# Householder steps: leading entry and squared norm from the bf16 pieces of the column, and another order of the steps

### What does this kernel compute?

```python
def _L2_gnn_ref(features, A, W1, b1, W2, b2):
    deg = jnp.sum(A, axis=0) + jnp.sum(A, axis=1) - jnp.diagonal(A)
    d_inv_sqrt = jnp.where(deg > 0, jax.lax.rsqrt(deg), 0.0)
    L = jnp.diag(deg) - A
    L_norm = d_inv_sqrt[:, None] * L * d_inv_sqrt[None, :]
    _, U = jnp.linalg.eigh(L_norm)
    agg = jnp.einsum('mn,bnd->bmd', U.T, features)
    ...
x = x + _L2_gnn_ref(h, adj, ...)
```

### What was edited?

In block rows 2 and 3 (r from 256) the leading entry comes from three bf16 matrix products of a unit column with the pieces of `XR`, and VectorE reads it from `upd`; `leading_again` falls away there. In block row 3 the squared norm comes from nine bf16 products of the pieces with one another, in place of ScalarE's square and the f32 product. From r = 256 VectorE reads the squared norm from `redb`, behind ScalarE's root, which signals `na` itself. In every step VectorE's list is reordered, and the next column waits for `xgn` in all block rows. The diff leaves out changes of indentation alone (a dropped `if j:`) and the name of the new semaphore `al`.

```diff
         XR = sb('XR', [P, 4, 3])
         XH = XR[:].bitcast(BF16)
+        unit = ident[:].bitcast(BF16)
         prodc = sb('prodc', [P, 4, 65])
         prodg = sb('prodg', [P, 4, 64])
...
                             in1=y[:, c].unsqueeze(2).broadcast_to([P, NB, 2]), op0=ALU.mult,
                             op1=ALU.subtract).then_inc(S['v'], 1)
+                def lead(r):
+                    return NA[:, r, 1:2] if r<256 else upd[:, 1, 0:1]
                 def sign(r):
-                    v.wait_ge(S['na'], r)
-                    v.tensor_scalar(sig1[:, 1:2], NA[:, r, 1:2], 0.0, -0.5, ALU.is_ge, ALU.add).then_inc(S['sgn'], 1)
+                    v.wait_ge(S['na'] if r<256 else S['al'], r if r<256 else r-255)
+                    v.tensor_scalar(sig1[:, 1:2], lead(r), 0.0, -0.5, ALU.is_ge, ALU.add).then_inc(S['sgn'], 1)
                 def twice_lead(r):
                     v.wait_ge(S['sgn'], r)
-                    v.tensor_scalar(pad[:, 0:1], NA[:, r, 1:2], sig1[:, 1:2], 4.0, ALU.mult,
+                    v.tensor_scalar(pad[:, 0:1], lead(r), sig1[:, 1:2], 4.0, ALU.mult,
                             ALU.mult).then_inc(S['pad'], 1)
                 def signed_norms(r):
+                    if r<256:
                     v.wait_ge(S['sgn'], r)
-                    v.tensor_scalar(sigs[:, 0:2], sig1[:], NA[:, r, 0:1], 1e-30, ALU.mult, ALU.add).then_inc(S['sigs'], 1)
+                        square = NA[:, r, 0:1]
+                    else:
+                        v.wait_ge(S['na'], r)
+                        square = redb[:, 0:1]
+                    v.tensor_scalar(sigs[:, 0:2], sig1[:], square, 1e-30, ALU.mult, ALU.add).then_inc(S['sigs'], 1)
                 def half_root(r):
                     v.wait_ge(S['pad'], r)
...
                     v.reciprocal(rcp[:], sigs[:, 1:3]).then_inc(S['rcp'], 1)
                 def refined(r):
-                    v.wait_ge(S['root'], r)
+                    v.wait_ge(S['rcp'], r)
                     v.scalar_tensor_tensor(out=sn[:], in0=sigs[:, 0:2], scalar=rcp[:, 1:2], in1=root[:], op0=ALU.mult,
                             op1=ALU.add).then_inc(S['sn'], 1)
...
                     c = slice(kb, 4)
                     j = r-first(r//PW)
-                    if kb==2:
-                        v.wait_ge(S['zn'], r)
-                    elif kb:
+                    if j:
                         v.wait_ge(S['xgn'], r)
                     v.wait_ge(S['redc'], r)
...
                     return r-1-r//PW
                 def step_0(r, kb, j):
-                    if j:
                         gather_g(r, kb, j)
                         sum_gather(r, j, kb)
...
                     signed_norms(r)
                     twice_lead(r)
-                    reciprocals(r)
                     half_root(r)
-                    if j:
+                    reciprocals(r)
                         prod_g(r, kb, j)
                     refined(r)
-                    if j:
                         sum_g(r, kb, j)
                     inverses(r)
-                    vector_u(r, kb)
                     matvec_sum(r, kb, j)
+                    vector_u(r, kb)
                     factor(r)
-                    if j:
                         corrected(r, kb)
-                    scaled_x(r, kb)
-                    if j:
                         prod_c(r, kb, j)
                     dot_uz(r, kb, j)
-                    if j:
                         sum_c(r, kb, j)
                     scaled_z(r, kb)
                     vector_y(r, kb, j)
+                    scaled_x(r, kb)
                     half_yu(r, kb)
                 def step_1(r, kb, j):
-                    if j:
                         gather_g(r, kb, j)
                         sum_gather(r, j, kb)
...
                     twice_lead(r)
                     signed_norms(r)
-                    reciprocals(r)
                     half_root(r)
-                    if j:
+                    reciprocals(r)
                         prod_g(r, kb, j)
                     refined(r)
-                    if j:
                         sum_g(r, kb, j)
                     matvec_sum(r, kb, j)
-                    inverses(r)
                     vector_u(r, kb)
-                    if j:
                         corrected(r, kb)
-                    factor(r)
-                    if j:
+                    inverses(r)
                         prod_c(r, kb, j)
                     dot_uz(r, kb, j)
-                    if j:
+                    factor(r)
                         sum_c(r, kb, j)
                     scaled_z(r, kb)
...
                     half_yu(r, kb)
                 def step_2(r, kb, j):
-                    if j:
                         gather_g(r, kb, j)
-                        sum_gather(r, j, kb)
                     sign(r)
+                    sum_gather(r, j, kb)
                     twice_lead(r)
                     signed_norms(r)
-                    reciprocals(r)
                     half_root(r)
+                    reciprocals(r)
                     matvec_sum(r, kb, j)
-                    if j:
-                        prod_g(r, kb, j)
                     refined(r)
-                    if j:
+                    prod_g(r, kb, j)
+                    inverses(r)
                         sum_g(r, kb, j)
                     vector_u(r, kb)
-                    if j:
                         corrected(r, kb)
                         prod_c(r, kb, j)
-                    inverses(r)
                     dot_uz(r, kb, j)
                     factor(r)
-                    if j:
                         sum_c(r, kb, j)
-                    scaled_x(r, kb)
-                    vector_y(r, kb, j)
                     scaled_z(r, kb)
+                    vector_y(r, kb, j)
+                    scaled_x(r, kb)
                     half_yu(r, kb)
                 def step_3(r, kb, j):
                     sign(r)
+                    twice_lead(r)
                     matvec_sum(r, kb, j)
                     signed_norms(r)
-                    twice_lead(r)
-                    reciprocals(r)
-                    if j:
-                        prod_g(r, kb, j)
                     half_root(r)
-                    if j:
+                    prod_g(r, kb, j)
+                    reciprocals(r)
                         sum_g(r, kb, j)
-                        prod_c(r, kb, j)
                     refined(r)
-                    if j:
                         corrected(r, kb)
+                    prod_c(r, kb, j)
                     vector_u(r, kb)
                     inverses(r)
                     dot_uz(r, kb, j)
                     factor(r)
-                    if j:
                         sum_c(r, kb, j)
                     scaled_z(r, kb)
...
                 def reflector(r, kb):
                     sign(r)
-                    signed_norms(r)
                     twice_lead(r)
-                    reciprocals(r)
+                    signed_norms(r)
                     half_root(r)
+                    reciprocals(r)
                     refined(r)
                     inverses(r)
...
                         split_first(r+1, kb)
                         v.wait_ge(S['ug'], r)
+                        if r+1<256:
                         leading_again(r+1, (r+1)//P)
                         split_second(r+1, kb)
...
                 def norm(r, kb, j):
                     c = slice(kb, 4)
+                    if kb<3:
                     a.wait_ge(S['x'], r)
                     a.activation(sqa[:, c], XR[:, c, 0], ACT.Square, accum_out=red[:, 0:1]).then_inc(S['sq'], 1)
...
                         a.copy(prodc[:, c, 2*j], A[:, c, r]).then_inc(S['ac'], 1)
                     a.wait_ge(S['red'], r)
+                    if r<256:
                     a.activation(sigs[:, 2:3], redb[:, 0:1], ACT.Sqrt)
                     a.copy(NA[:, r, :], redb[:, 0:2]).then_inc(S['na'], 1)
+                    else:
+                        a.activation(sigs[:, 2:3], redb[:, 0:1], ACT.Sqrt).then_inc(S['na'], 1)
+                        a.wait_ge(S['sigs'], r)
+                        a.copy(NA[:, r, 0:1], sigs[:, 0:1])
                 def step(r, kb, j):
                     c = slice(kb, 4)
...
                 def pcount(r):
                     return r-1-r//PW
+                def leading(r):
+                    b = r//P
+                    q = 2*(r%P)+1
+                    t.wait_ge(S['xs'], r)
+                    for k in (1, 3, 5):
+                        mm = t.matmul(upd[:, 1, 0:1], unit[:, q:q+1].broadcast_to([P, P]), XH[:, b, k:k+1], start=k==1,
+                                stop=k==5)
+                    mm.then_inc(S['al'], 1)
+                def square(r):
+                    for i, k in ((5, 5), (5, 3), (3, 5), (5, 1), (3, 3), (1, 5), (3, 1), (1, 3), (1, 1)):
```

(139 more changed lines are left out.)

### What did one profiled run look like?

One profiled execution on the slowest core, in us unless ns is written; L12 is line 12 of the kernel. 1 busy time (PEld: TensorE's weight loads), 2 busy tenths in 40 slices (PEclk: granted clock), 3 DMA queues, 4 the chain that ended last, 5 costly groups with the idle time before them and its releaser, 6 DMA issues. The chain is left out here.

```text
span 4316.2 us, 76873 instructions
## 1 busy us (share of the span) xinstructions
PE 3274.1 (76%) x22412; PEld 2424.0 (56%) x22412; DVE 3344.9 (77%) x21713; ACT 1761.6 (41%) x6955; POOL 99.7 (2%) x185
## 2 busy tenths in 40 slices
PE   5787887777777777766666778778768418999997
PEld 5776776676676666666655445444434404555554
DVE  8898988888898888977777888898889983333332
ACT  2333343333333333333333546555547302444443
POOL 0000000000000000000000000000000000100010
PEclk5555555555555555555555889889879759999999
DMA  3000000000000000000000000000000000000000
GB/s 102 2 2 2 2 2 2 2 2 2 2 2 1 1 1 1 1 1 1 1 1 1 1 1 1 1 1 1 1 1 1 1 20 1 5 5 10 5 5 10
DMA packets 15166, 22.12 MB, mean 5 GB/s; under 512 B 621, under 2 KB 10394, under 8 KB 14234
## 3 DMA queue, kind: packets, MB, share of 16 engines
q1 hardware_dynamic: 14746, 17.20, 1.3%
HBM read 10.90 MB, written 6.29 MB: 4 GB/s over the span
## 5 line engine op out<-in xcount | busy, mean ns | idle before, releaser
L1262 PE MATMUL hh_redc<-hh_rc,g_ones 128*128 128x1 f32 x1020 | 299.0, 362 | 374.8 <-DVE hh_rc L885 374.8
L1231 PEld LDWEIGHTS hh_yps<-hh_XR,g_ag 128*128 128x128 bf16 x11469 | 509.6, 116 | 60.2 <-issue 58.2
L1180 ACT ACTIVATE hh_ry<-hh_z,g_ident 128x1 f32<-128x1 f32 x510 | 150.2, 294 | 871.4 <-DVE hh_z L876 844.5
L1262 PEld LDWEIGHTS hh_redc<-hh_rc,g_ones 128*128 128x128 f32 x1020 | 255.4, 311 | 442.9 <-DVE hh_rc L885 442.9
L1231 PE MATMUL hh_yps<-hh_XR,g_ag 128*128 128x3 bf16 x11469 | 417.8, 167 | 45.9 <-issue 44.0
L1265 PE MATMUL hh_upd<-hh_ry,g_ones 128*128 128x2 f32 x1020 | 284.3, 348 | 99.2 <-DVE hh_ry L897 80.5
L616 PE MATMUL p_gate<-p_hs,g_wihT 128*128 128x256 f32 (+2 forms) x624 | 319.7, 620 | 16.2 <-DVE p_hh L473 9.1
L1265 PEld LDWEIGHTS hh_upd<-hh_ry,g_ones 128*128 128x128 f32 x1020 | 255.4, 311 | 127.5 <-issue 127.0
L532 ACT ACTIVATE p_ga<-p_gate,g_bl 128x256 f32<-128x256 f32 (+2 forms) x312 | 175.5, 564 | 333.0 <-PE p_gate L618 226.4
L1690 DVE TENSOR_TENSOR g_YT<-ew_C,ew_PR 128x56 f32<-128x56 f32 x1280 | 277.0, 216 | 41.7
L1227 PE MATMUL hh_redb<-hh_red,g_ones 128*128 128x2 f32 x1022 | 285.2, 349 | 31.5 <-ACT hh_sqa L1162 7.1
(11 more groups left out here) (478 smaller groups left out, 7789.9 us busy)
## 6 DMA issues: line engine op xcount, KB each, us to landing
out_dram<-p_ob SPq DMA_DIRECT2D x16, 256.0 KB, 2.4
g_V<-in_adj_dram SPq DMA_DIRECT2D x1, 1024.0 KB, 5.7
lstm_weights<-g_wihT SPq DMA_DIRECT2D x1, 1024.0 KB, 4.0
lstm_weights<-g_whhT SPq DMA_DIRECT2D x1, 1024.0 KB, 6.0
g_wihT<-lstm_weights SPq DMA_DIRECT2D x1, 1024.0 KB, 4.7
g_whhT<-lstm_weights SPq DMA_DIRECT2D x1, 1024.0 KB, 6.8
g_w<-in_L_gnn_W_dram SPq DMA_DIRECT2D x1, 512.0 KB
su_w<-in_L_gnn_W_dram SPq DMA_DIRECT2D x2, 128.0 KB
```

The costliest lines, as they stand in the source:

```text
L1231: mm = t.matmul(yps[:, 3*mb:3*mb+3], Ab[:, k, nb, mb*P:(mb+1)*P], XH[:, nb, 1::2], start=(nb==kb and k==0), stop=(nb==3 and k==2))
L1262: t.matmul(redc[:, j:j+1], ones[:], rc[:], start=True, stop=True).then_inc(S['redc'], 1)
```

### How long did it take before?

| | |
|---|---|
| time, median of 3 runs (lowest, highest) | 4314.94 us (4314.36, 4319.4) |
| the profiled execution's own time, its span | 4317.93 us, 4316.2 us |
| busy: PE, PEld, DVE, ACT, POOL | 76%, 56%, 77%, 41%, 2% |
| TensorE clock granted up to about 2200 us | 0.50 (behind 2400 us about 0.9) |
| steps of the reduction | from about 100 us to about 2350 us |
| time from one column to the next, kb = 0, 1, 2, 3 | 4.51, 4.18, 4.29, 4.00 us |

### What was predicted before the run?

Each step was taken as bound by whichever of TensorE's and VectorE's lists reaches the dot last; block rows 3 to 0 gave -13.6, +4, -8.7 and nothing, summed as -18 us, so 4297 us, between 4280 and 4319.

### Did it help?

Change in run time: -1.8%.

The changed kernel took 4237.22 us (median; 4235.89 to 4237.93) against 4315.89 us for the kernel before on the same chip: a ratio of 0.9816, 95% interval 0.9804 to 0.9829, 79 us less.

The account below looks back on a forecast made before the run.

Parts of the forecast that it names:

- Block row 3, predicted -13.6 us: Block row 3: sign starts some 0.4 us earlier, panel sums become the limit, dot about 0.11 us earlier, times 124 steps.
- the panel sums leave TensorE about 0.1 us later: Block row 3: twelve new products replace one f32 pair; the panel sums end about 0.1 us later and become the limit.
- the price of the small products: TensorE's list: three such loads took 0.34 us in block row 3; three products cost about 0.26 us in block row 2.
- Block row 2, predicted +4 us: Block row 2: three products cost about 0.26 us, 0.20 us idle takes most, the inverse's move the rest; +0.03 us put.
- Block row 1, predicted -8.7 us: Block row 1: the factor moves behind the dot, where VectorE waits anyway; -0.07 us in 124 steps.
- Block row 0, predicted nothing: Block row 0: scaled column moves behind the dot, but TensorE's row product holds the product in front of it; no gain.
- The way to the other side: Block rows 2 and 3: new products hold TensorE up 0.2 us beyond its gaps, block row 1 gains nothing; slower 0.13.

### Why was the prediction too small?

**The main cause.** Block rows 2 and 3 make 63 of the 80 us gained. There VectorE's scalar chain, from the sign of the column's leading entry to the product with the panel sums (`prod_g`), held each step: the chain could not start before ScalarE had copied the entry, and TensorE's finished panel sums (`grb`) lay waiting for it. The timeline of the kernel before, in a step of block row 3 (column at 2102.39 us):

```profile
2103.59 0.67 PE L1257 MATMUL hh_grb<-hh_PNL,hh_XR 128*128 128x62 f32 x2
...
2104.47 0.20 DVE L850 TENSOR_TENSOR hh_prodg<-hh_PNL,hh_grb 128x62 f32<-128x62 f32 x1
```

The sums are there at 2104.26 us and lie for 0.21 us. Over all steps of block row 3 the median of this gap was 0.27 us; after the change it is 0.04 us. The bf16 products bring the leading entry in 0.5 us sooner, and the new order lets sign and its product run in that time; then the panel sums are taken almost as soon as they are there. For block row 3 a run shows it: with sign alone made to wait until ScalarE's root in block rows 2 and 3, and everything else as changed, the sums of block row 3 ended just as early, lay for 0.34 us (median), and 37.6 of the 39.3 us were lost. (That kernel as a whole was no faster than the one before, with a ratio of 1.0009, as in block row 2 the new order also made TensorE wait behind the late sign.) For block row 2 no run holds the entry alone apart: with the new pieces under VectorE's old order the product there started 2.25 us behind the column in place of 2.40 (medians), which fits the same cause. The other parts count too. Under that old order block row 3 gained 18.4 us in place of 39.3 and block row 2 14.7 in place of 24.0; the new order without the pieces made them 7.6 and 11.0 us longer. With ScalarE's square and the f32 product for the squared norm put back in block row 3, 23.7 of its 39.3 us were lost.

**Block row 3, predicted -13.6 us, measured -39.3 us.** The prediction let VectorE start early and saw TensorE's panel sums as the next limit. That was right: they hold the step now, as nine added small products lengthened it by 0.24 us. What failed is the step "the panel sums leave TensorE about 0.1 us later". They end 1.775 us behind the column against 1.813 before (medians), so 0.04 us *earlier*, and VectorE's product with them starts at 1.81 in place of 2.08 us. The mis-sized term is the price of the small products. I took it from a row of three loads with 0.34 us, in which the first load stands under the f32 pair ahead of it. In the changed kernel three loads of that form take 0.16 us; from start to start of the next group the three products take 0.10 us and the nine 0.24 us (medians), so 0.34 us for twelve, where the f32 pair before had occupied about 0.42 us (0.698 to 1.114 us behind the column). In the step that I had read the dot of u and z (`dot_uz`), on which the next column hangs, came 0.26 us earlier in place of 0.11, and the 0.14 us by which the sums beat the forecast are nearly all of the difference. The rest comes from earlier steps of the panels, where the sums had lain longer: the median step is 0.31 us shorter. I also counted the reciprocals as done ahead of that product; in the new list they stand behind it, and the root ahead. The Trainium skill ("FP8 and Floating Point Precision", TensorE Precision Notes) states that a true FP32 product takes four passes through the array. The price here is more than fourfold: the f32 pair with two columns occupied TensorE as long as some fifteen of the bf16 products with one column (0.42 / 0.027); no run shows what it is made of.

**Block row 2, predicted +4 us, measured -24.0 us.** The prediction put the gain of the early entry at nothing here and counted only what the three products cost TensorE, 0.26 us less 0.20 us of idle time. Both failed. The three products took 0.10 us, and the panel sums end only 0.06 us later (2.158 to 2.214 us, medians). And I judged by a step at the end of a panel, where the product began 0.04 us behind the sums and TensorE looked like the limit. At a panel's start the same kernel looks otherwise; this is the timeline of the kernel before, third step of a panel of block row 2:

```profile
1587.47 0.16 DVE L846 TENSOR_REDUCE hh_gs<-hh_gp 128x4 f32<-128x8 f32 x1
...
1587.72 0.57 PE L1254 MATMUL hh_grb<-hh_gs,g_ones 128*128 128x4 f32 x2
1587.83 0.15 DVE L802 TENSOR_SCALAR hh_sig<-hh_NA 128x1 f32<-128x1 f32 x1 [0.20 <-ACT hh_NA L1171]
...
1588.68 0.15 DVE L850 TENSOR_TENSOR hh_prodg<-hh_PNL,hh_grb 128x8 f32<-128x8 f32 x1
```

The sums are there at 1588.29 us and are taken 0.39 us later, behind sign, norms, reciprocals and root. The median of this gap was 0.38, 0.29, 0.18 and 0.06 us in the four quarters of a panel: the sums take longer as the panel grows, and the scalar chain does not, with the product at 2.40 us behind the column in all four. After the change the gap is 0.04 to 0.09 us in all of them, and the steps are on average 0.23, 0.20, 0.17 and 0.15 us shorter. Even the step at the panel's end that I had read gained 0.14 us up to the dot, where I had forecast +0.03. Before the change it had (column at 1701.43 us):

```profile
1702.48 0.28 DVE L841 TENSOR_TENSOR hh_gp<-hh_PNL,hh_XR 128x120 f32<-128x120 f32 x1
...
1703.85 0.28 DVE L850 TENSOR_TENSOR hh_prodg<-hh_PNL,hh_grb 128x120 f32<-128x120 f32 x1
```

VectorE's gather (the first row), whose sums TensorE adds up to the panel sums, starts 1.05 us behind the column there and 0.99 us after the change, and the panel sums start 0.06 us sooner with it, as the last product of the step before, on which they depend, starts 0.13 us behind the column in place of 0.19. From VectorE's product with the panel sums to the dot it took 0.97 us before and 0.89 after: that list became shorter by 0.08 us, where I had given it about 0.03.

**Block row 1, predicted -8.7 us, measured -13.6 us.** The order alone does this: with it and nothing else, block row 1 takes 580.4 us, as in the changed kernel (580.6). The predicted part, the factor moved behind the dot, is there: from the product with the panel sums to the dot it takes 0.06 to 0.07 us less in every quarter of a panel. The prediction left out the other part, the half root moved ahead of the reciprocals. These two parts were not run one by one. The timeline of a step of block row 1 in the kernel before:

```profile
1203.60 0.22 DVE L809 TENSOR_SCALAR hh_sigs<-hh_sig,hh_NA 128x2 f32<-128x2 f32 x1
...
1203.85 0.17 DVE L816 RECIPROCAL hh_rcp<-hh_sigs 128x2 f32<-128x2 f32 x1
1203.94 0.20 DVE L812 SCALAR_TENSOR_TENSOR hh_root<-hh_sig,hh_sigs,hh_pad 128x2 f32<-128x2 f32 x1
...
1204.05 0.22 DVE L850 TENSOR_TENSOR hh_prodg<-hh_PNL,hh_grb 128x66 f32<-128x66 f32 x1
```

And in the changed kernel:

```profile
1189.64 0.22 DVE L817 TENSOR_SCALAR hh_sigs<-hh_sig,hh_NA 128x2 f32<-128x2 f32 x1
1189.77 0.21 DVE L820 SCALAR_TENSOR_TENSOR hh_root<-hh_sig,hh_sigs,hh_pad 128x2 f32<-128x2 f32 x1
1189.90 0.16 DVE L824 RECIPROCAL hh_rcp<-hh_sigs 128x2 f32<-128x2 f32 x1
1190.01 0.23 DVE L858 TENSOR_TENSOR hh_prodg<-hh_PNL,hh_grb 128x66 f32<-128x66 f32 x1
```

The reciprocals read what the norms write and start 0.25 us behind them either way. The root does not, starts 0.13 us behind them, and fills that hole; the product follows the norms after 0.37 us in place of 0.45 us. The Trainium skill ("VectorE: DVE Perf Modes", The DRAIN you can't avoid) says that a next operation which is not held may start before the pipe of the one ahead has emptied; these rows agree, 0.13 us behind an operation of 0.22 us. This part pays in the first half of a panel alone; in the second the product starts 0.04 us behind TensorE's sums, and no sooner behind the column than before.

**Block row 0, predicted nothing, measured -3.0 us.** The sum is near by luck, as it is made of two parts that I did not see: steps in the first quarter of the panels grew by 0.09 us, those in the last shrank by 0.16 us. The first has the size that the next column's wait for the scaled column gave there when it alone was added to the kernel before (0.08 us). For the second, the prediction said that moving the scaled column behind the dot gains nothing, as TensorE's row product holds the product in front of the dot, with 0.04 us between them in the step read. That failed in the second half of the panels. This is the kernel before, near the end of a panel:

```profile
671.54 0.65 PE L1237 MATMUL hh_upd<-hh_PNL,g_ident 128*128 128x52 f32 x2
672.41 0.36 DVE L859 TENSOR_TENSOR hh_prodc<-hh_PNL,hh_upd 128x208 f32<-128x208 f32 x1
```

Here 0.22 us lie between them. The medians were 0.04, 0.04, 0.13 and 0.23 us in the four quarters of a panel, and 0.04 us in all of them after the change, with the order alone too: VectorE's list held these steps, and the scaled column is the one operation that left it ahead of the product (that move was not run by itself).

**The way to the other side** that the prediction named, with 4335 us, was new products that hold up TensorE's list in block rows 2 and 3. The hold-up is there, but small: the panel sums end 0.06 us later in block row 2 and no later in block row 3. The price was also too low by its own terms, as the 0.2 us that it took in 248 steps are 50 us, and block row 1 without its gain would have made it about 4355 us.

### What carries over to other kernels?

Where two strands join, read in the trace how long the finished strand lies waiting, and read it at the start, the middle and the end of a loop whose operands grow: in block rows 0 and 2 one sample named a limit that held only in a part of each panel. An operand that arrives earlier gives its full gain only if the engine's list lets its user run then (18.4 in place of 39.3 us in block row 3 under the old list), and a list made for early operands costs time when they come late. A short sum over the partitions can go to TensorE as a few bf16 products where the pieces exist already, and skip another engine's copy.

### What did the runs show of the hardware?

- A bf16 product of a broadcast column (128x128 weights) with one column took 0.027 us in a row of nine at a granted clock of 0.5, its weight load included; adding nine moved all behind them by 0.24 us.
- A second semaphore wait ahead of VectorE's next column in block row 0 lengthened the way from the end of TensorE's sum to the column from 0.040 to 0.107 us (medians), though the added wait had been met long before. The kernel's time did not show it (ratio 0.9996, 0.9987 to 1.0005).
